# Two layers of cross-attention: earlier loads, maxima further ahead, a later root and sixteen places for probabilities

## The chip, the cores and the metric

The kernel runs on one core of one Trainium2 chip. The metric is the device time in microseconds (us) of one execution. The engines are named as in the profile: PE is the matrix engine (PEld its loading of weights), DVE the vector engine, ACT the scalar engine, POOL the GpSimd engine, SP the engine that issues the DMA transfers here.

## What is computed

Two cross-attentions follow each other on `x` (4 x 256 x 512), both with keys and values from the same context `ctx` (4 x 1601 x 512), 32 heads of 16 numbers each. The first has weights with low-rank additions (rank 16) and 8 key heads shared by 4 query heads each; the second has biases, a mask over the context and a normalisation over the row at the end. Cut to what matters:

```python
lin = lambda x, W, A, B: x @ W + 2.0 * (x @ A @ B)          # layer 1, for q, k, v, o
q, k, v = lin(x, Wq, Aq, Bq), lin(ctx, Wk, Ak, Bk), lin(ctx, Wv, Av, Bv)   # 32 query heads, 8 key heads
x = x + lin(softmax(q @ k.T / 4) @ v, Wo, Ao, Bo)
Q, K, V = x @ Wq.T + bq, ctx @ Wk.T + bk, ctx @ Wv.T + bv                  # layer 2, 32 heads
y = x + softmax(where(mask, Q @ K.T / 4, -inf)) @ V @ Wo.T + bo
out = (y - mean(y)) / sqrt(var(y) + 1e-5) * ln_g + ln_b
```

## The kernel before

**Units.** The attention is cut into 64 units of 4 heads of one batch, 256 queries each: units 0 to 31 are layer 1 (8 for each batch), units 32 to 63 layer 2. The 1601 keys are cut into 13 tiles of 124. For each tile the PE makes scores in two halves (`score`, lines 929 and 934), ACT takes the exponential of each half (line 1028) into one of `PLACES` = 12 places of `p_sb` (two for a tile), and the PE multiplies with the values (`value`, line 952), which sum up in one bank over the 13 tiles. So 26 exponentials make a unit, and those with 113 rows are its last tile's.

**Maxima.** The largest score of each query is needed before its exponentials. So each unit's scores are made a second time, earlier, in 32 chunks of 128 queries by 402 keys (`max`, line 909, into a ring of three banks), and DVE reduces each (line 1130). When the 32 are done, `collect` and `turn m` transpose the maxima, DVE writes them (line 1151), and SP brings them with four DMAs as two extra rows for each half into `q_stack` (line 1398, the "rows" below). Scores wait for these (line 926), so the exponential needs no other subtraction.

**Stacks.** The keys of a unit lie in `k_stack`, in one of three groups. SP loads a group with six DMAs out of `k_dram` (line 1383), and in layer 2 with two more for the mask (line 1389). One group serves two units in layer 1 and one in layer 2. The load for unit u + 2 is issued when unit u is entered; in layer 2 SP waits there until all scores of unit u - 1 are done (line 1373), since they read the group that is overwritten.

**Background.** The keys, values, queries and outputs are products with `ctx_sb`, `xt_sb` and `att_t` (`k`, `v`, `q`, `o`). `ctx_sb` holds the context of one batch in four pieces. When the last user of a piece is done, the next batch's piece is loaded into it (`load ctx`, line 1302), eight batches in all (four for each layer). Keys go back to `k_dram` (`write k`).

**The order** of all this is written out before the kernel is built, by the class `Plan`: it holds rough times of PE, ACT and DVE and picks what comes next. `main` (line 512) takes a `max` first where the maxima are behind a line, which is `LEAD` = 12 chunks ahead of the scores (line 528), then background that has budget, then a score, then a `max` that is not yet due, then a run of values of 4 or 5 tiles (`burst`, line 483). A score is made only while fewer than 6 tiles are without values (`places`, line 525). Maxima may start on unit u + 2 while unit u is scored, if they are behind the line, unit u + 2's stack load has been put into the order and its queries have been turned (`max_open`, line 233). The queries are turned (`turn q`, line 889) at the first run of values that ends over 2 us after unit u is entered (lines 304 and 461). Every engine then runs its part of the list in order, and SP too: what stands in front of a DMA on SP holds it up.

**Prologue.** SP loads the low-rank factors of `k` and `q`, the weights, the context, then rows of ones and zeros for `k_stack` (line 1323) and the mask; the factors of `v`, the write of the keys, the first stack, `wo`, the factors of `o`, the weights of layer 2 and the rest follow in the order of the list. `fold` (lines 823 and 1091) adds the factors' product to the weights.

**Root.** At the end of each batch of layer 2, `sums`, `variance`, `centre`, `inverse` and `normalise` on DVE and `root` on ACT (line 1074) are put one by one between tiles (`norm`, line 589).

Of the kernel before, what the change touches and what calls it, by code (L numbers as in the profile page):

```python
# [22 lines left out]
class Plan:  # L23
# [4 lines left out]
    def __init__(self, B, UB, QT, KT, NT, CT, NC, NM, CHUNKS, LEAD, RING, chunks_of_keys):  # L28
# [25 lines left out]
        self.todo, self.writes = [], []  # L54
# [39 lines left out]
    def read(self):  # L94
# [11 lines left out]
        if kind == "k":  # L106
            self.write_keys(None)
            for c in (2 * name[2], 2 * name[2] + 1):
                self.key_number[name[1], c] = self.keys
                self.split_number["k", name[1], c] = self.splits  # L110
                self.keys += 1
                self.splits += 1
                self.step("read k", name[1], c)
                self.writes.append((self.now + 3, ("write k", name[1], c)))
        elif kind == "v":
            for n in range(len(self.readings(name[2]))):
                self.step("read v", name[1], name[2], n)
        elif kind == "q":
            self.split_number[name] = self.splits
            self.splits += 1  # L120
            self.step("read q", name[1])
        else:
            z = name[1]
            for q in range(self.QT):
                self.step("read o", z, q)
            if z == self.B - 1:
                self.step("load wo1")
            if z >= self.B:
                b = z - self.B
                self.slow += [("sums", b, q) for q in range(self.QT)]  # L130
                self.slow += [("variance", b), ("root", b)]
                self.slow += [("centre", b, r) for r in range(self.QT)] + [("inverse", b)]
                self.slow += [("normalise", b, r) for r in range(self.QT)]
# [37 lines left out]
    def done(self, name):  # L171
        kind, seq = name[0], name[1]
        if kind in "kv":
            z, chunks = self.ctx_of(name)
            for c in chunks:
                self.chunk_product[c] = name
                self.ctx_users[z][c] -= 1
                if self.ctx_users[z][c] == 0 and z + 1 < 2 * self.B:
                    self.ctx_after[z + 1, c] = name
                    self.ctx_now[c], self.ctx_since[c] = z + 1, self.now  # L180
                    self.step("load ctx", z + 1, c)
# [97 lines left out]
    def turn(self, entry):  # L279
# [6 lines left out]
        self.ring(*name)  # L286
        if kind == "turn m" and self.next_stack == name[1] + 2:
# [29 lines left out]
    def prologue(self):  # L317
# [7 lines left out]
        self.step("load w", "wo")  # L325
        self.step("load lora", "o")
# [50 lines left out]
    def ready(self, entry):  # L377
# [10 lines left out]
        if kind in "kv":  # L388
            z, chunks = self.ctx_of(name)
            return all(self.ctx_now[c] == z and (z == 0 or self.ctx_since[c] + 2 <= self.now) for c in chunks)  # L390
# [75 lines left out]
    def load_stack(self):  # L466

        self.step("stack", self.next_stack)
        self.stacked, self.next_stack = self.next_stack, None

    def score(self, s, half):
        u, i = divmod(s, self.NT)
        n = 2 * s + half
        self.enter("half", half, self.score_free[n % 2])
# [6 lines left out]
        self.write_keys(s)  # L481

# [29 lines left out]
    def main(self):  # L512
        NT, CHUNKS = self.NT, self.CHUNKS
        total, s, half, places = self.UNITS * NT, 0, 0, 6
        while self.values_done < total:
# [10 lines left out]
            score_wait = max(0.0, self.score_free[(2 * s + half) % 2] - self.begins("half", half)) if score else None  # L526
# [60 lines left out]
    NORM = {"sums": 950, "variance": 200, "root": 0, "centre": 620, "inverse": 200, "normalise": 620}  # L587
# [8 lines left out]
def cross_attention_pair(nc, x, xT, ctxT, mask, w0, w1, out):  # L596
    B, S, H = x.shape
    T = ctxT.shape[2]
    P = 128
# [29 lines left out]
    LEAD = 12  # L629
    PLACES = 12  # L630
# [40 lines left out]
    with ctx:  # L671
# [40 lines left out]
        lora_a = att_t[0:RANK, :, :].rearrange("p k s -> p (k s)")  # L712
        lora_b = att[0:RANK, :, :].rearrange("p q h -> p (q h)")
# [28 lines left out]
        s_w = {n: sem(f"s_w_{n}") for n in ("a0", "b0", "a1", "b1", "wq", "wk0", "wv0", "wo", "wk1", "wv1", "wq1", "wo1",  # L742
# [6 lines left out]
        s_m = [sem(f"s_m{i}") for i in range(3)]  # L749
# [14 lines left out]
        lora_slot = {"k": 0, "q": 1, "v": 0, "o": 1}  # L764
# [36 lines left out]
        def lora_loaded(e, n):  # L801
            s = lora_slot[n]
            e.wait_ge(s_w[f"a{s}"], 16 if n in "kq" else 32)
            e.wait_ge(s_w[f"b{s}"], 16 if n in "kq" else 32)
# [10 lines left out]
        def tensor(engine):  # L815
            e = Once(engine)
            for kind, *a in steps:
                if kind == "fold":
# [5 lines left out]
                                  lora_a[:, s * H + k * P:s * H + (k + 1) * P], lora_b[:, s * H:s * H + w],  # L824
# [94 lines left out]
                elif kind == "score":  # L919
# [6 lines left out]
                    e.wait_ge(s_m[u % 3], 64 * (u // 3 + 1))  # L926
# [149 lines left out]
        def vector(engine):  # L1076
# [8 lines left out]
            for kind, *a in steps:  # L1085
# [32 lines left out]
                elif kind == "read turn q":  # L1118
# [4 lines left out]
                    if u >= 3:  # L1123
                        e.wait_ge(s_m[u % 3], 64 * (u // 3))
# [21 lines left out]
                elif kind == "read turn m":  # L1146
                    u, = a
                    e.wait_ge(s_made["turn m"], u + 1)
                    if u >= 2:
                        e.wait_ge(s_m[(u - 2) % 3], 64 * ((u - 2) // 3 + 1))  # L1150
# [136 lines left out]
        def sync(engine):  # L1287
            e = Once(engine)

            def load_lora(n):  # L1290
                s = lora_slot[n]
                if n in "vo":
                    e.wait_ge(s_made["fold"], fold_count["k" if n == "v" else "q"])
                engine.dma_start(lora_a[:, s * H:(s + 1) * H], w0[f"A{n}T"]).then_inc(s_w[f"a{s}"], 16)
                engine.dma_start(lora_b[:, s * H:s * H + widths[n]], w0[f"B{n}"]).then_inc(s_w[f"b{s}"], 16)
# [9 lines left out]
            def load_xt(b):  # L1305
                if b >= 2:
# [11 lines left out]
            engine.dma_start(wv0[:, :, :], by_tile(w0["Wv"])).then_inc(s_w["wv0"], 16)  # L1318
            e.wait_ge(s_x_rows, X_ROWS)
# [14 lines left out]
            for kind, *a in steps:  # L1334
                if kind == "load lora":
                    load_lora(a[0])
                elif kind == "load w":
                    engine.dma_start(wo[:, :, :], by_tile(w0["Wo"])).then_inc(s_w["wo"], 16)
# [53 lines left out]
                elif kind == "read turn m":  # L1392
                    u, = a
                    e.wait_ge(s_taken["turn m"], u + 1)
                    for half in range(2):
                        for part in range(2):
                            at, of = 64 * half + XROW + 1 + part, ROWS // 2 * (2 * half + part)
                            engine.dma_start(raw(q_stack[at:at + 1, u % 3, :, :]).rearrange("o j (q n) -> o (j q) n", n=P),
                                             raw(m_turned[of:of + ROWS // 2, u % 2, :])).then_inc(s_m[u % 3], 16)
# [48 lines left out]
```

## Time and profile before

| | us |
|---|---|
| median of 3 runs | 1794.33 |
| lowest, highest | 1787.55, 1794.78 |
| the profiled execution | 1788.64 |
| its span, first to last instruction | 1786.9 |
| PE busy in it | 1696.2 |
| DVE busy | 1256.7 |
| ACT busy | 1022.5 |

The page gives each engine's busy time and its chain of waits; a PE that is busy there is not a PE at its peak, because ends of matmuls are modelled. The PE clock that was granted (PEclk) is a share of 2.4 GHz: 1.00 is 2.4 GHz, 0.50 is 1.2 GHz, and the profile's clock has no other level, so a mean of 0.83 over 20 us is 6.8 us at 1.2 GHz.

### The profile page before, as it was taken

How to read it: one execution, taken by the hardware profiler on the slowest of the kernel's cores; microseconds unless marked ns; L12 is line 12 of the kernel's file. 1: busy time of each engine (PE TensorE's matmuls, PEld its weight loads, DVE VectorE, ACT ScalarE, POOL GpSimd, SP SyncE). 2: the span in 40 equal slices, each digit the busy share in tenths (PEclk: the TensorE clock that was granted, in tenths of full speed). 3: DMA queues.
4: the chain of work that ended last, by engine and by line, in shares of the span. 5: the costliest groups of instructions: out<-in, count | busy, mean ns of one | idle time of the engine just before them, and what ended most of it. 6: DMA issues, size and time to landing. Idle time of an engine off the chain costs nothing.

```text
span 1786.9 us, 43754 instructions
## 1 busy us (share of the span) xinstructions
PE 1696.2 (95%) x18340; PEld 1193.5 (67%) x18340; DVE 1256.7 (70%) x2743; ACT 1022.5 (57%) x1896; POOL 176.3 (10%) x260
## 2 busy tenths in 40 slices
PE   6799999999999999999999999998999989999996
PEld 4566666676656766665667777776777677777663
DVE  2667776777758788776765776776777767777661
ACT  0056665666656666665655655665666656666554
POOL 2010121102120001121201100000000000000000
PEclk9799999999999999999999999999999999999997
DMA  8832335212353222224433444442554245344310
GB/s 203 234 81 48 66 84 151 48 32 72 84 151 66 30 48 62 63 84 125 101 42 77 85 80 106 58 58 42 104 86 57 38 64 118 44 59 58 46 25 13
DMA packets 65029, 138.12 MB, mean 77 GB/s; under 512 B 12540, under 2 KB 49436, under 8 KB 64832
## 3 DMA queue, kind: packets, MB, share of 16 engines
q1 hardware_dynamic: 64832, 135.33, 37.6%
q8 instruction: 144, 2.36, 0.6%
q14 instruction: 53, 0.43, 0.1%
HBM read 97.84 MB, written 34.89 MB: 74 GB/s over the span
## 4 chain that ended last, share of the span: by engine, by line
PE 86%; DMA 5%; DVE 3%; ACT 2%; SPq 2%; issue 1%; POOL 0%; DVEq 0%; ACTq 0%; POOLq 0%
PE value L952 21%; PE ring L909 13%; PE work L840 12%; PE work L860 11%; PE score L934 8%; PE score L929 8%; PE work L885 3%; PE work L990 3%; DMA k_stack<-k_dram 2%; PE ring L897 2%; PE work L868 1%; DVE chunk_max L1130 1%; ACT p_sb L1028 1%; DMA ctx_sb<-ctxT 1%; PE ring L962 1%
## 5 line engine op out<-in xcount | busy, mean ns | idle before, releaser
L1028 ACT ACTIVATE p_sb<-score 124x512 f32<-124x512 f32 (+1 forms) x1664 | 931.8, 598 | 639.8 <-PE score L934 317.7
L1130 DVE TENSOR_REDUCE chunk_max<-ring 128x1 f32<-128x402 f32 x2048 | 1055.8, 569 | 202.3 <-PE ring L909 187.8
L909 PE MATMUL ring<-k_stack,q_stack 64*128 64x402 f32 x2048 | 780.6, 454 | 16.3 <-DMA k_stack<-k_dram 10.5
L952 PE MATMUL value<-p_sb,v_sb 124*32 124x256 f32 x6656 | 422.5, 389 | 0.2 <-ACT p_sb L1028 0.2
L909 PEld LDWEIGHTS ring<-k_stack,q_stack 64*128 64x128 f32 x2048 | 356.9, 188 | 86.4 <-DVE chunk_max L1130 32.3
L934 PE MATMUL score<-q_stack,k_stack 64*124 64x256 f32 (+1 forms) x1664 | 362.3, 324 | 23.8 <-DMA q_stack<-few_rows 15.4
L929 PE MATMUL score<-q_stack,k_stack 64*124 64x512 f32 (+1 forms) x832 | 381.3, 503 | 1.9 <-ACT p_sb L1028 1.5
L860 PE MATMUL work<-wv,ctx_sb 64*124 64x128 f32 x3840 | 371.3, 278 | 3.1 <-issue 1.6
L860 PEld LDWEIGHTS work<-wv,ctx_sb 64*124 64x124 f32 x3840 | 341.2, 185 | 13.3 <-PE work L860 7.1
L840 PE MATMUL work<-ctx_sb,wk 64*128 64x402 f32 x1280 | 309.2, 518 | 6.2 <-DMA ctx_sb<-ctxT 4.9
L952 PEld LDWEIGHTS value<-p_sb,v_sb 124*32 124x32 f32 x6656 | 190.9, 111 | 160.7 <-issue 54.0
L934 PEld LDWEIGHTS score<-q_stack,k_stack 64*124 64x124 f32 (+1 forms) x1664 | 238.9, 184 | 79.6 <-ACT p_sb L1028 32.6
L929 PEld LDWEIGHTS score<-q_stack,k_stack 64*124 64x124 f32 (+1 forms) x832 | 144.3, 183 | 78.7 <-ACT p_sb L1028 42.7
L840 PEld LDWEIGHTS work<-ctx_sb,wk 64*128 64x128 f32 x1280 | 150.4, 189 | 31.0 <-issue 9.4
L1256 POOL CAST k_parts<-full 128x402 fp32r<-128x402 f32 x80 | 41.6, 520 | 634.8 <-ACT full L1039 623.3
L1267 POOL CAST q_nat<-full 128x512 fp32r<-128x512 f32 x32 | 19.7, 617 | 824.5 <-DVE full L1115 666.5
L885 PE MATMUL work<-wq,xt_sb 64*128 64x128 f32 x1024 | 94.3, 290 | 5.3 <-ACT v_sb L1050 2.1
L885 PEld LDWEIGHTS work<-wq,xt_sb 64*128 64x128 f32 x1024 | 81.7, 193 | 16.1 <-PE work L885 6.8
L1125 DVE CAST q_stack<-ring 128x512 fp32r<-128x512 f32 x64 | 44.0, 689 | 50.8 <-PE ring L897 48.5
L990 PE MATMUL work<-wo,att_t 64*128 64x512 f32 x256 | 77.8, 624 | 0.8 <-ACT att_t L1060 0.6
L1258 POOL TENSOR_TENSOR k_parts<-full,k_parts 128x402 fp32r<-128x402 f32 x80 | 77.3, 966 | 6.4
L1050 ACT ACTIVATE v_sb<-work 124x512 f32<-124x512 f32 (+2 forms) x100 | 38.4, 455 | 58.1 <-PE work L860 48.8
(66 smaller groups left out, 553.4 us busy)
## 6 DMA issues: line engine op xcount, KB each, us to landing
k_stack<-k_dram SPq DMA_DIRECT2D x288, 200.1 KB
k_dram<-k_parts SPq DMA_DIRECT2D x60, 402.0 KB, 2.7
ctx_sb<-ctxT SPq DMA_DIRECT2D x24, 992.0 KB, 6.9
k_dram<-k_parts SPq DMA_DIRECT2D x20, 395.0 KB, 3.3
q_stack<-few_rows SPq DMA_DIRECT2D x256, 2.0 KB
wq<-l_Wq SPq DMA_DIRECT2D x2, 1024.0 KB, 12.7
xt_sb<-xT SPq DMA_DIRECT2D x4, 512.0 KB, 13.0
wo<-l_Wo SPq DMA_DIRECT2D x2, 1024.0 KB, 9.0
```

The lines of the kernel that those rows point to most:

```text
L840: done = engine.matmul(work[:, n, 0:MW], w[rows, k, col * P:(col + 1) * P], ctx_sb[rows, k, lo:lo + MW], start=(p == 0), stop=(p == 2 * KT ...
L860: done = engine.matmul(work[0:TT, n, j * P:(j + 1) * P], ctx_sb[rows, k, t0:t0 + TT], w[rows, k, col * P:(col + 1) * P], start=(p == 0), s ...
L885: done = engine.matmul(work[:, n, 0:P], xt_sb[rows, z % 2, k, n * P:(n + 1) * P], wq[rows, k, col * P:(col + 1) * P], start=(p == 0), stop ...
L909: engine.matmul(ring[bank_of["max", u, half, m]][:, 0:MW], q_stack[rows, u % 3, j, q * P:(q + 1) * P], k_stack[rows, 2 * (z % 3) + (u % 2 ...
L929: engine.matmul(score_bank[n % 2][0:tn, :], k_stack[rows, slot + u % 2, t0:t0 + tn], q_stack[rows, u % 3, :, :].rearrange("p j q -> p (j q)"),
L934: done = engine.matmul(score_bank[n % 2][0:tn, j * S:(j + 1) * S], k_stack[rows, slot + j, t0:t0 + tn], q_stack[rows, u % 3, j, :], start= ...
L952: done = engine.matmul(value_bank[32 * j:32 * j + 32, 0:S], v_sb[0:tn, seq % 2, i, head * VW:head * VW + 32], p_sb[0:tn, (2 * n + j % 2) % ...
L990: done = engine.matmul(work[:, n, :], att_t[rows, k, n * P:(n + 1) * P], wo[rows, k, :], start=(p == 0), stop=(p == 2 * KT - 1))
L1028: engine.activation(p_sb[0:tn, n % PLACES, :], score_bank[n % 2][0:tn, :], ACT.Exp, scale=SCALE).then_inc(s_exp, 1)
L1125: engine.tensor_copy(q_stack[:, u % 3, :, :].rearrange("d j q -> d (j q)"), ring[bank_of["turn q", u]][:, :]).then_inc(s_taken["turn q"], 1)
L1130: engine.tensor_reduce(chunk_max[:, u % 2, half, m // NM, m % NM:m % NM + 1], ring[bank_of["max", u, half, m]][:, 0:MW], AX.X, ALU.max)\
L1258: engine.tensor_tensor(dst[:, 1, :], one, dst[:, 0, :], ALU.subtract).then_inc(s_part, 1)
```

## The change

- **Loads.** `wo` and the factors of `o` are loaded right after `wv0`, ahead of the rows for `k_stack`, the mask and all that follows; the factors get a place of their own in the second half of `xt_sb`, whose first load then waits for `fold o`. Pieces of the context are no longer loaded where their last user ends, but at the next score, or behind the stack load if a unit has been entered and its stack load is not yet in the order. Products of a new piece are ready 4 tiles after its load instead of 2.
- **Maxima.** `LEAD` is 20 instead of 12. Scores of unit u are planned no earlier than 4.5 us after `turn m` of u. The four rows have one semaphore for each half instead of one for all, so that the first half's scores wait for two rows.
- **Root.** `centre` comes ahead of `root`, and `inverse` three tiles behind `root`.
- **Places.** `PLACES` is 16 instead of 12, and scores may run 8 tiles ahead of the values instead of 6. Values are still taken in runs of up to 5 tiles.

```diff
@@ Plan.read
-                self.slow += [("variance", b), ("root", b)]
-                self.slow += [("centre", b, r) for r in range(self.QT)] + [("inverse", b)]
+                self.slow += [("variance", b)] + [("centre", b, r) for r in range(self.QT)]
+                self.slow += [("root", b), ("time",), ("time",), ("inverse", b)]
@@ Plan.done
-                    self.ctx_now[c], self.ctx_since[c] = z + 1, self.now
-                    self.step("load ctx", z + 1, c)
+                    self.ctx_now[c], self.ctx_since[c] = z + 1, None
+                    self.ctx_loads.append((z + 1, c))
@@ Plan.turn
+        if kind == "turn m":
+            self.rows_at[name[1]] = max(self.vector_free, end + self.HOP) + 4500
@@ Plan.prologue
-        self.step("load w", "wo")
-        self.step("load lora", "o")
@@ Plan.ready
-            return all(self.ctx_now[c] == z and (z == 0 or self.ctx_since[c] + 2 <= self.now) for c in chunks)
+            return all(self.ctx_now[c] == z and (z == 0 or self.ctx_since[c] is not None and self.ctx_since[c] + 4 <= self.now) for c in chunks)
@@ Plan.load_stack
         self.stacked, self.next_stack = self.next_stack, None
+        self.load_ctx()
+
+    def load_ctx(self):
+        for z, c in self.ctx_loads:
+            self.step("load ctx", z, c)
+            self.ctx_since[c] = self.now
+        self.ctx_loads = []
@@ Plan.score
-        self.enter("half", half, self.score_free[n % 2])
+        self.enter("half", half, max(self.score_free[n % 2], self.rows_at[u]))
...
+        if self.next_stack is None:
+            self.load_ctx()
@@ Plan.main
-        total, s, half, places = self.UNITS * NT, 0, 0, 6
+        total, s, half, places = self.UNITS * NT, 0, 0, 8
...
-            score_wait = max(0.0, self.score_free[(2 * s + half) % 2] - self.begins("half", half)) if score else None
+            score_wait = max(0.0, max(self.score_free[(2 * s + half) % 2], self.rows_at[u]) -
+                             self.begins("half", half)) if score else None
@@ cross_attention_pair
-    LEAD = 12
-    PLACES = 12
+    LEAD = 20
+    PLACES = 16
...
-        lora_a = att_t[0:RANK, :, :].rearrange("p k s -> p (k s)")
-        lora_b = att[0:RANK, :, :].rearrange("p q h -> p (q h)")
+        lora_a = [att_t[0:RANK, 2 * i:2 * i + 2, :].rearrange("p k s -> p (k s)") for i in range(2)]
+        lora_b = [att[0:RANK, i, :] for i in range(2)]
+        lora_a.append(xt_sb[0:RANK, 1, 0:2, :].rearrange("p k s -> p (k s)"))
+        lora_b.append(xt_sb[0:RANK, 1, 2:4, :].rearrange("p k s -> p (k s)"))
...
-        s_m = [sem(f"s_m{i}") for i in range(3)]
+        s_m = [[sem(f"s_m{i}{half}") for half in range(2)] for i in range(3)]
@@ score, in tensor()
-                    e.wait_ge(s_m[u % 3], 64 * (u // 3 + 1))
+                    e.wait_ge(s_m[u % 3][half], 32 * (u // 3 + 1))
@@ load_xt, in sync()
+                if b == 1:
+                    e.wait_ge(s_made["fold"], fold_count["o"])
@@ sync()
             engine.dma_start(wv0[:, :, :], by_tile(w0["Wv"])).then_inc(s_w["wv0"], 16)
+            load_lora("o")
+            engine.dma_start(wo[:, :, :], by_tile(w0["Wo"])).then_inc(s_w["wo"], 16)
             e.wait_ge(s_x_rows, X_ROWS)
...
-                elif kind == "load w":
-                    engine.dma_start(wo[:, :, :], by_tile(w0["Wo"])).then_inc(s_w["wo"], 16)
```

Left out are the same splits of waits on the rows' semaphores at `read turn q` and `read turn m`, the places of the factors in `fold`, and the names of semaphores.

## Rows read from the trace of the kernel before

**Rows 1.** The page: span, and busy us (share) xinstructions of each engine.

```profile
span 1786.9 us, 43754 instructions
PE 1696.2 (95%) x18340; PEld 1193.5 (67%) x18340; DVE 1256.7 (70%) x2743; ACT 1022.5 (57%) x1896; POOL 176.3 (10%) x260
```

**Rows 2.** PE's waits: line waited for: us in total, times, longest us.

```profile
PE score L934 <- DMA q_stack<-few_rows: 15.4, 7, 3.9
PE ring L909 <- DMA k_stack<-k_dram: 10.5, 3, 3.8
PE work L823 <- DMA att<-l_Bo: 10.3, 1, 10.3
PE score L934 <- ACT p_sb L1028: 7.3, 5, 2.5
...
PE ring L909 <- DMA k_stack<-few_rows: 1.6, 1, 1.6
```

**Rows 3.** Stretches: us, busy by engine, then granted clock, DMA share, GB/s.

```profile
300.00:320.00 20.00, 16.20 (x135) 10.25 (x133) 9.27 (x23) 8.19 (x17) 2.93 (x4) 0.83 0.56 92
...
820.00:840.00 20.00, 18.69 (x148) 11.90 (x149) 14.45 (x30) 10.21 (x18) 0.00 (x0) 0.91 0.14 47
900.00:920.00 20.00, 18.39 (x216) 12.96 (x214) 11.07 (x26) 10.68 (x21) 1.26 (x2) 0.93 0.20 31
...
1740.00:1760.00 20.00, 16.49 (x133) 8.75 (x130) 1.27 (x5) 9.99 (x18) 0.00 (x0) 0.83 0.01 1
```

**Rows 4.** Timeline of SP and PE in the prologue: start, us, what, [idle before].

```profile
39.97 2.67 SPq L1383 DMA_DIRECT2D k_stack<-k_dram  x6
...
44.51 0.59 PE L1009 MATMUL ring<-ident,p_sb 13*124 13x13 f32 x4 [1.60 <-DVE p_sb L1098]
55.42 7.16 PE L823 MATMUL work<-att,att_t 16*128 16x512 f32 x8 [10.32 <-DMA att<-l_Bo]
62.51 1.04 PE L909 MATMUL ring<-k_stack,q_stack 64*128 64x402 f32 x3
```

**Rows 5.** Stretches of the prologue, columns as in group 3.

```profile
40.00:50.00 10.00, 3.00 (x22) 2.35 (x20) 4.05 (x10) 0.00 (x0) 1.26 (x2) 0.67 0.95 124
50.00:56.00 6.00, 0.58 (x1) 0.49 (x2) 0.00 (x0) 0.00 (x0) 0.00 (x0) 0.50 1.03 293
```

**Rows 6.** Timeline of SP in unit 0, columns as in group 4.

```profile
82.26 2.60 SPq L1398 DMA_DIRECT2D q_stack<-few_rows  x4
84.90 2.77 SPq L1383 DMA_DIRECT2D k_stack<-k_dram  x6
```

**Rows 7.** Chain that ended last, in unit 0: start us, us, what.

```profile
88.18 12.86 DMA ctx_sb<-ctxT
```

**Rows 8.** Timeline of SP and ACT at the end of unit 7.

```profile
289.51 1.54 SPq L1302 DMA_DIRECT2D ctx_sb<-ctxT  x3
...
291.38 0.60 ACT L1028 ACTIVATE p_sb<-score 113x512 f32<-113x512 f32 x1 [0.41 <-PE score L929]
```

**Rows 9.** Timeline of SP, ACT and PE at the entry of unit 39.

```profile
1116.46 2.64 SPq L1383 DMA_DIRECT2D k_stack<-k_dram  x6
...
1118.48 1.08 ACT L1028 ACTIVATE p_sb<-score 124x512 f32<-124x512 f32 x2 [0.51 <-PE score L934]
...
1119.32 0.66 PE L897 MATMUL ring<-ident,q_nat 128*128 128x128 f32 x4
...
1124.42 1.09 ACT L1028 ACTIVATE p_sb<-score 124x512 f32<-124x512 f32 x2 [0.16 <-PE score L934]
```

**Rows 10.** The last stretch of that stack's load, columns as in group 3.

```profile
1126.00:1128.00 2.00, 2.00 (x32) 1.16 (x26) 0.30 (x2) 0.00 (x0) 0.00 (x0) 1.00 0.19 24
```

**Rows 11.** Timeline of PE and ACT in unit 40.

```profile
1146.80 2.27 ACT L1028 ACTIVATE p_sb<-score 124x512 f32<-124x512 f32 x4 [0.28 <-PE score L934]
...
1150.66 0.66 PE L897 MATMUL ring<-ident,q_nat 128*128 128x128 f32 x4
```

**Rows 12.** ACT's waits: the longest of line 1028, columns as in group 2.

```profile
ACT p_sb L1028 <- PE score L934: 317.7, 342, 7.3
```

**Rows 13.** Timeline of ACT at the first root.

```profile
1221.12 1.28 ACT L1074 ACT_TABLE_LOAD   x1
1222.42 0.20 ACT L1074 ACTIVATE rstd<-rstd 128x2 f32<-128x2 f32 x1
```

More of the change, by code:

```diff
@@ L53, in __init__ @@
         self.ctx_now, self.ctx_since, self.chunk_product = [0] * NC, [0] * NC, [None] * NC
-        self.todo, self.writes = [], []
+        self.rows_at = {}
+        self.todo, self.writes, self.ctx_loads = [], [], []
         self.stacked, self.next_stack = 1, None
@@ L585, in main @@
         assert not self.todo and self.current is None
-    NORM = {"sums": 950, "variance": 200, "root": 0, "centre": 620, "inverse": 200, "normalise": 620}
+    NORM = {"sums": 950, "variance": 200, "root": 0, "time": 0, "centre": 620, "inverse": 200, "normalise": 620}
     def norm(self):
@@ L740, in cross_attention_pair @@
         s_x_rows = sem("s_x_rows")
-        s_w = {n: sem(f"s_w_{n}") for n in ("a0", "b0", "a1", "b1", "wq", "wk0", "wv0", "wo", "wk1", "wv1", "wq1", "wo1",
+        s_w = {n: sem(f"s_w_{n}") for n in ("a0", "b0", "a1", "b1", "a2", "b2", "wq", "wk0", "wv0", "wo", "wk1", "wv1", "wq1", "wo1",
                                             "rows", "cols", "mask", "x")}
@@ L763, in cross_attention_pair @@
         widths = {"k": NKV * HD, "v": NKV * HD, "q": H, "o": H}
-        lora_slot = {"k": 0, "q": 1, "v": 0, "o": 1}
+        lora_slot = {"k": 0, "q": 1, "v": 0, "o": 2}
         folded = {"k": wk0, "q": wq, "v": wv0, "o": wo}
@@ L802, in lora_loaded @@
             s = lora_slot[n]
-            e.wait_ge(s_w[f"a{s}"], 16 if n in "kq" else 32)
-            e.wait_ge(s_w[f"b{s}"], 16 if n in "kq" else 32)
+            e.wait_ge(s_w[f"a{s}"], 32 if n == "v" else 16)
+            e.wait_ge(s_w[f"b{s}"], 32 if n == "v" else 16)
             e.wait_ge(s_w[{"k": "wk0", "q": "wq", "v": "wv0", "o": "wo"}[n]], 16)
@@ L823, in tensor @@
                     engine.matmul(work[:, bank_of["fold", n, k], 0:w],
[L824 removed]
+                                  lora_a[s][:, k * P:(k + 1) * P], lora_b[s][:, 0:w],
                                   start=True, stop=True).then_inc(s_made["fold"], 1)
@@ L1123, in vector @@
                     if u >= 3:
-                        e.wait_ge(s_m[u % 3], 64 * (u // 3))
+                        for half in range(2):
+                            e.wait_ge(s_m[u % 3][half], 32 * (u // 3))
                     engine.tensor_copy(q_stack[:, u % 3, :, :].rearrange("d j q -> d (j q)"),
@@ L1149, in vector @@
                     if u >= 2:
-                        e.wait_ge(s_m[(u - 2) % 3], 64 * ((u - 2) // 3 + 1))
+                        for half in range(2):
+                            e.wait_ge(s_m[(u - 2) % 3][half], 32 * ((u - 2) // 3 + 1))
                     engine.tensor_copy(m_turned[:, u % 2, :], ring[bank_of["turn m", u]][0:2 * ROWS, 0:P])\
@@ L1291, in load_lora @@
                 s = lora_slot[n]
[L1292 to L1295, printed above, removed]
+                if n == "v":
+                    e.wait_ge(s_made["fold"], fold_count["k"])
+                engine.dma_start(lora_a[s], w0[f"A{n}T"]).then_inc(s_w[f"a{s}"], 16)
+                engine.dma_start(lora_b[s][:, 0:widths[n]], w0[f"B{n}"]).then_inc(s_w[f"b{s}"], 16)
             def load_ctx(z, c):
@@ L1398, in sync @@
                             engine.dma_start(raw(q_stack[at:at + 1, u % 3, :, :]).rearrange("o j (q n) -> o (j q) n", n=P),
-                                             raw(m_turned[of:of + ROWS // 2, u % 2, :])).then_inc(s_m[u % 3], 16)
+                                             raw(m_turned[of:of + ROWS // 2, u % 2, :])).then_inc(s_m[u % 3][half], 16)
                 elif kind == "normalise":
```

## The prediction

> **What bounds the kernel now.** I read the page first, then PE's waits, then the clock by stretches, then the order of work at three places. PE is busy 1696 of 1787 us [rows 1], so what is to be had is in PE's idle time and in its clock. The waits of PE show where: 15.4 us in seven waits for the rows of the maxima, 10.5 us in three for a stack, 10.3 us in one for the factor Bo, 7.3 us in five for an exponential [rows 2]. The stretches show a second price: after four of the seven row waits and after all three stack waits the granted clock fell to 1.2 GHz for a while. A mean of 0.83 over 20 us is 6.8 us at 1.2 GHz, in which PE does 3.4 us of work. The three stretches at stack waits (0.83, 0.83, 0.91) lose 8.6 us, the four at row waits (0.93 and three times 0.83) 11.6 us; the first and last of each stand in [rows 3]. So a wait of 3 us costs some 4.7 to 6.4 us.
>
> **Loads, prologue.** PE turns the mask at 44.51, then waits 10.32 us for Bo, runs `fold o` for 7.16 us and starts the first maxima at 62.51 [rows 4]. With `wo` and the factors loaded early that wait goes. What is late next is the first stack. It is issued at 39.97 [rows 4], and the DMA engines move 124 GB/s up to 50 us and 293 after it [rows 5]: the stack's long rows are the slow part, so it lands at about 50. `wo` with two factors is 1.1 MB, 3.7 us at 293 GB/s; SP now passes it ahead of the ones, the mask, the factors of `v`, the key writes and that stack, so all these move by up to 3.7 us, and the stack to about 53. `fold o` ends by then (45.1 + 7.2, still at 1.2 GHz). Maxima start at 53 instead of 62.5: 9.5 us gained, 7 at least.
>
> **Loads, context.** I expect this to be given back in unit 0. Before, the first two pieces of the next context were issued at 75.8 and later used without a wait. Now they go behind the rows and the stack. In the new times the rows are issued at about 73 instead of 82.26 and the stack at 75.5 instead of 84.90 [rows 6], the pieces at 78.5. Two pieces behind a stack took 12.86 us after the last issue [rows 7], so they land at 91.5. The first product of the new keys is due for use four tiles into unit 0, at some 82 (scores from 76.5, 1.1 us of ACT for a tile's two halves [rows 9], and some maxima between). That is a new PE wait of up to 9.5 us; it is nothing if the order has other work to put there. I take 9.5, because the plan has budget left for that product and takes it before scores. Prologue and unit 0 together: 0, from -9.5 to +5 with a slow clock behind the wait.
> The three stack waits in layer 1 come from context pieces issued ahead of a stack on SP. At unit 8 three pieces were issued at 289.51, before ACT had the last tile of unit 7 at 291.38 [rows 8]. The new rule holds a piece back to the next score unless a unit has been entered; a score still follows there, so the pieces stay ahead of the stack. I leave these 10.5 us and their 8.6 us of clock where they are (-19 to +10). The wait of `xt` for `fold o` delays nothing: batch 1's queries come 8 units later.
>
> **Maxima, what they save.** With the line 8 chunks further ahead, `turn m` of a unit comes a quarter of a unit earlier, some 6 us, where the seven waits were at most 3.9 us [rows 2]. All seven go: -15.4 and -11.6 of clock, -27. The split semaphore and the 4.5 us in the plan act on the same waits and add nothing.
>
> **Maxima, what they cost.** This decides the sign. The line lets maxima of unit u + 2 begin when LEAD + 32 s / 13 passes 32: with 12 that is 8.1 tiles into unit u, with 20 it is 4.9. The first such maximum needs the stack of u + 2, which in layer 2 cannot be issued before the last score of unit u - 1. At unit 39 SP issues it at 1116.46 and the fifth tile's exponentials begin at 1124.42 [rows 9], its scores half a us before, at about 1124. The load is done only at the end of the stretch from 1126 to 1128, with a DMA share of 0.19 left [rows 10]; I take 1127.3. At 8.1 tiles that is no wait; at 4.9 PE, which runs in order, would stand for 3.3 us, and values and scores behind the maximum with it. One thing holds the maximum back: the queries of u + 2 must have been turned. At unit 39 they were, at 1119.32 [rows 9]. At unit 40 they are turned behind the run of five values, at 1150.66, after the fifth tile's exponentials in the four that begin at 1146.80 [rows 11]; then the maximum comes at about 1152 and finds its stack. Reading all 32 stacks of layer 2 in this way, 14 follow unit 39's pattern (first unit 30, last unit 59). Twelve of them would wait 1.5 to 3.5 us, 2.7 in the mean. The bounds: none, if in the new order the turn always comes behind the values, and 49 us, the sum over all 32, with 7.2 and 4.8 us for the late stacks at units 33 and 35. I take twelve: 32 us, and 20 us of clock (twelve times 1.7 us, as after the 3.05 us wait of the 0.91 stretch [rows 3]), so +52. With 49 us and as much clock it would be +85.
>
> **Root.** A root puts 2.8 us on ACT: two table loads of 1.28 and 0.20 for the root [rows 13]. They stay, two tiles later; PE waited 2 to 2.5 us behind each of the three inside the loop, a part of the 7.3 [rows 2]. I take 0; -9 if other work covers them all, +3 if later is worse. The Trainium skill, ScalarE: Activation LUTs, section What ACT_TABLE_LOAD costs, gives 1283 ns for a load and some 1380 ns more for draining. The load agrees with the trace, the drain is not seen: the root follows 0.02 us behind the load. By that page the three would hold 16 us instead of 8.4, and the bound for the gain would be twice as large.
>
> **Places.** ACT's waits at line 1028 name scores only [rows 12]; no row names values, so no exponential waited for a place. In the order of before only 30 of 1664 halves are scored with five tiles open, where six was the limit. More room is worth 0 here; I allow -15 for better runs of values and +5. The Trainium skill, Perfetto Trace Analysis, section Identifying the Most-Contended Engine, says that the same gap repeating on the busiest engine can mean too few buffers; here that fits the three stack groups, which the change leaves, and not the places.
>
> **The sum.** Against the profiled 1788.6: prologue and unit 0 0, rows -27, stacks +52, root and places 0: 1813.6. The profiled run lies 0.3% under the median of 1794.3 and in the range of the three; I forecast 1814.
>
> **The rivals.** (a) Faster: the turn of the queries falls behind the run of values nearly everywhere, as at unit 40, so the early line finds its stacks. It decides at a turn later than the fifth tile's scores. Then 1788.6 - 27 = 1761, and 1752 if unit 0 keeps its 9.5. For it: 18 of 32 units are so now. Against: the turn hangs on a run that ends 2 us into the unit, which the change leaves alone. (b) Balance: five or six waits, 22 to 26 us, against 27: about 1788. (c) The full bill, 49 us of waits and the clock with them: 1788.6 - 27 + 85 = 1847. (d) Places and root help as well as (a): 1735; against it speak [rows 12]. That the loads don't do what they say is in the forecast already, at unit 8.
>
> **How the numbers follow.** Forecast 0.40, (a) 0.30, (b) 0.13, (c) 0.10, (d) 0.07. About 0.5% is what a measurement can tell from no change, 9 us here. Faster 0.37, same 0.13, slower 0.50. The range leaves out (d) and the upper part of (c): 1748 to 1848; the forecast's own is 1800 to 1835.
>
> **What would show it.** Right: no waits of score for few_rows in the list of PE's waits; L823 no longer waiting for Bo and the first maxima at 53; a wait of `work` for `ctxT` in unit 0; waits of line 909's `ring` for k_dram or few_rows of over 30 us in more than ten places, most of them 6 to 9 us after a layer 2 unit's start. Wrong: if those stay at three or four, (a) holds and the order of turns has moved; if the runs of values grow longer or ACT's idle time shrinks much, the places were worth something.

## The result and the profile after

The changed kernel takes 1830.82 us (median of 4 runs, 1828.55 to 1836.1); the kernel before, beside it, 1794.55 us. The ratio is 1.0212, with a 95% interval of 1.0175 to 1.0249: it is slower. The profiled execution took 1830.73 us, 42.1 us more than that of before.

The page of the changed kernel: span, then busy time of each engine.

```profile
span 1828.9 us, 43842 instructions
PE 1703.5 (93%) x18340; PEld 1204.3 (66%) x18340; DVE 1254.8 (69%) x2743; ACT 1021.1 (56%) x1896; POOL 176.0 (10%) x260
```

Against [rows 1] PE has 7.3 us more of busy time and 34.7 us more of idle time (1828.9 - 1703.5 = 125.4, before 90.7). So PE stands, and the list of its waits in the changed kernel tells where:

```profile
PE ring L923 <- DMA k_stack<-few_rows: 53.9, 20, 8.9
PE work L854 <- DMA ctx_sb<-ctxT: 13.2, 2, 10.1
PE ring L923 <- DMA k_stack<-k_dram: 12.5, 3, 5.8
PE score L948 <- ACT p_sb L1042: 9.7, 9, 2.7
```

Against [rows 2] the row waits (15.4 us) and the wait for Bo (10.3 us) are gone, and 20 waits of the maxima (line 923, before 909) for a stack of layer 2 have come; two of them, 4.8 us, stand in units 30 and 31 already. `few_rows` there are the mask's two rows, which SP issues right behind the six key loads of a stack. Two of these waits in PE's timeline, with SP's issues ahead of them; the number in brackets is the idle time:

```profile
956.06 2.91 SPq L1401 DMA_DIRECT2D k_stack<-k_dram  x6
959.01 1.23 SPq L1407 DMA_DIRECT2D k_stack<-few_rows  x2
...
969.00 0.67 PE L923 MATMUL ring<-k_stack,q_stack 64*128 64x402 f32 x1 [3.81 <-DMA k_stack<-few_rows]
```

```profile
1294.67 0.95 SPq L1318 DMA_DIRECT2D ctx_sb<-ctxT  x2
1295.66 2.98 SPq L1401 DMA_DIRECT2D k_stack<-k_dram  x6
1298.68 1.23 SPq L1407 DMA_DIRECT2D k_stack<-few_rows  x2
...
1312.43 0.67 PE L923 MATMUL ring<-k_stack,q_stack 64*128 64x402 f32 x1 [8.86 <-DMA k_stack<-few_rows]
```

The first stack is issued 2 us into unit 33. The second, at unit 45, has two pieces of the context ahead of it on SP, and PE stands 8.86 us. Three stretches of 20 us around such waits (us, busy time by engine, then granted clock, DMA share, GB/s) show the second price, a PE at 1.2 GHz around and behind the wait:

```profile
960.00:980.00 20.00, 16.18 (x197) 12.57 (x194) 8.33 (x22) 7.02 (x14) 0.00 (x0) 0.83 0.36 44
1302.00:1322.00 20.00, 11.14 (x114) 7.50 (x111) 7.16 (x19) 5.38 (x10) 0.00 (x0) 0.74 0.42 57
1630.00:1650.00 20.00, 16.66 (x181) 12.13 (x179) 12.42 (x29) 9.22 (x18) 0.00 (x0) 0.91 0.36 49
```

The start of each unit, read from the first exponential in ACT's timeline, cuts the 42.0 us of span: the first exponential comes at 79.85 us (6.8 earlier than before), unit 1 begins at 124.8 (4.4 later), layer 2 at 924.8 instead of 917.4 (3.0 more in units 1 to 31). Layer 2, up to the last exponential, lasts 888 us instead of 853 (35.4 more), and the end is 0.7 us shorter. The row that begins unit 1:

```profile
124.77 1.08 ACT L1042 ACTIVATE p_sb<-score 124x512 f32<-124x512 f32 x2 [1.35 <-PE score L943]
```

### The profile page after: what moved, and what is told of

Its sections match the earlier page's. It is cut to its first block, busy times and chain, and to the rows that moved or that the text cites. A ratio compares the mean times of both kernels' runs of the same rounds, so it can differ in the third digit from the quotient of the medians.

```text
span 1828.9 us, 43842 instructions
## 1 busy us (share of the span) xinstructions
PE 1703.5 (93%) x18340; PEld 1204.3 (66%) x18340; DVE 1254.8 (69%) x2743; ACT 1021.1 (56%) x1896; POOL 176.0 (10%) x260
## 4 chain that ended last, share of the span: by engine, by line
PE 75%; DMA 13%; SPq 6%; DVE 2%; ACT 2%; issue 1%; POOL 0%; DVEq 0%; POOLq 0%; ACTq 0%
PE value L966 19%; PE ring L923 12%; PE work L854 11%; DMA k_stack<-few_rows 9%; PE work L874 9%; PE score L943 7%; PE score L948 6%; SPq L1401 3%; PE work L899 3%; PE work L1004 2%; DMA k_stack<-k_dram 2%; PE work L882 2%; DVE chunk_max L1145 1%; PE ring L911 1%; PE ring L976 1%
## 5 line engine op out<-in xcount | busy, mean ns | idle before, releaser
L923 PE MATMUL ring<-k_stack,q_stack 64*128 64x402 f32 x2048 | 782.7, 458 | 71.2 <-DMA k_stack<-few_rows 53.9
L923 PEld LDWEIGHTS ring<-k_stack,q_stack 64*128 64x128 f32 x2048 | 352.5, 187 | 156.4 <-issue 92.0
L966 PE MATMUL value<-p_sb,v_sb 124*32 124x256 f32 x6656 | 434.7, 397 | 0.1
L874 PE MATMUL work<-wv,ctx_sb 64*124 64x128 f32 x3840 | 378.0, 278 | 0.8
L943 PE MATMUL score<-q_stack,k_stack 64*124 64x512 f32 (+1 forms) x832 | 371.3, 497 | 1.6 <-ACT p_sb L1042 0.8
L948 PE MATMUL score<-q_stack,k_stack 64*124 64x256 f32 (+1 forms) x1664 | 356.4, 319 | 9.9 <-ACT p_sb L1042 9.7
L854 PE MATMUL work<-ctx_sb,wk 64*128 64x402 f32 x1280 | 305.4, 517 | 14.5 <-DMA ctx_sb<-ctxT 13.2
L966 PEld LDWEIGHTS value<-p_sb,v_sb 124*32 124x32 f32 x6656 | 194.9, 113 | 168.4 <-issue 63.9
L899 PE MATMUL work<-wq,xt_sb 64*128 64x128 f32 x1024 | 90.5, 291 | 5.2 <-ACT v_sb L1064 1.7
L1174 DVE COPY o_sb<-value 128x256 f32<-128x256 f32 x64 | 27.1, 423 | 63.1 <-PE value L966 63.1
```

Of the source, the lines that this page charges most:

```text
L854: done = engine.matmul(work[:, n, 0:MW], w[rows, k, col * P:(col + 1) * P], ctx_sb[rows, k, lo:lo + MW], start=(p == 0), stop=(p == 2 * KT ...
L874: done = engine.matmul(work[0:TT, n, j * P:(j + 1) * P], ctx_sb[rows, k, t0:t0 + TT], w[rows, k, col * P:(col + 1) * P], start=(p == 0), s ...
L899: done = engine.matmul(work[:, n, 0:P], xt_sb[rows, z % 2, k, n * P:(n + 1) * P], wq[rows, k, col * P:(col + 1) * P], start=(p == 0), stop ...
L923: engine.matmul(ring[bank_of["max", u, half, m]][:, 0:MW], q_stack[rows, u % 3, j, q * P:(q + 1) * P], k_stack[rows, 2 * (z % 3) + (u % 2 ...
L943: engine.matmul(score_bank[n % 2][0:tn, :], k_stack[rows, slot + u % 2, t0:t0 + tn], q_stack[rows, u % 3, :, :].rearrange("p j q -> p (j q)"),
L948: done = engine.matmul(score_bank[n % 2][0:tn, j * S:(j + 1) * S], k_stack[rows, slot + j, t0:t0 + tn], q_stack[rows, u % 3, j, :], start= ...
```

## The experiments

The theory: what costs is PE standing in layer 2 for stacks that the maxima want earlier than they land, since the line was moved from 12 to 20 chunks. The rivals: the new order costs by itself (with longer stretches of one kind of work), the new rule for the context costs, or the places do. All kernels in one table; "stacks" are PE's waits of the maxima for `k_stack`, "rows" those of the scores for `q_stack`, and the clock is the mean granted over the span. Each ratio is against the kernel before, run on the same chip: it took 1789.4 us beside e1 to e4, 1793.0 beside e5 to e8 and 1790.1 beside e9 to e12, and differences of medians between these groups are good to a few us only.

| kernel | median us | ratio, 95% | span | PE busy | stacks | rows | clock |
|---|---|---|---|---|---|---|---|
| before | 1794.55 | | 1786.9 | 1696.2 | 12.1 | 15.4 | 0.972 |
| after (line 20) | 1830.82 | 1.0212 (1.0175 to 1.0249) | 1828.9 | 1703.5 | 66.4 | 0 | 0.963 |
| e1, line 12 | 1757.59 | 0.9846 (0.9805 to 0.9887) | 1752.7 | 1681.1 | 7.7 | 1.4 | 0.981 |
| e2, before with line 20 | 1844.94 | 1.0317 (1.0288 to 1.0346) | 1842.4 | 1700.2 | 78.0 | 0 | 0.964 |
| e3, gate | 1785.98 | 0.9980 (0.9964 to 0.9997) | 1783.1 | 1691.3 | 33.1 | 0 | 0.974 |
| e4, twelve places | 1834.46 | 1.0256 (1.0228 to 1.0285) | 1833.9 | 1706.9 | 66.6 | 0 | 0.960 |
| e5, no key loads in layer 2 | 1755.25 | 0.9800 (0.9757 to 0.9843) | 1753.3 | 1679.1 | 13.0 | 0 | 0.978 |
| e6, line 12, context rule of before | 1750.23 | 0.9774 (0.9732 to 0.9817) | 1747.7 | 1684.8 | 9.9 | 1.1 | 0.981 |
| e7, line 12, twelve places | 1761.34 | 0.9848 (0.9796 to 0.9900) | 1755.0 | 1684.9 | 9.0 | 0 | 0.979 |
| e8, before with the due time | 1759.66 | 0.9819 (0.9771 to 0.9868) | 1759.2 | 1689.3 | 9.9 | 0 | 0.978 |
| e9, e6 with line 16 | 1783.04 | 0.9965 (0.9939 to 0.9990) | 1782.7 | 1700.4 | 25.7 | 0 | 0.973 |
| e10, e6 with line 8 | 1773.88 | 0.9925 (0.9897 to 0.9952) | 1770.9 | 1705.1 | 4.0 | 1.3 | 0.985 |
| e11, line 12, no due time | 1778.71 | 0.9943 (0.9920 to 0.9966) | 1772.4 | 1689.8 | 12.2 | 9.0 | 0.972 |
| e12, e6 with the root of before | 1752.09 | 0.9824 (0.9777 to 0.9870) | 1744.0 | 1681.4 | 9.4 | 1.1 | 0.984 |

One sum over the traces helps to read the table. Reckon that PE does half as much at 1.2 GHz as at 2.4, and take from its busy time half of what lies in stretches at 1.2 GHz. By this estimate 1655 us are left in the changed kernel and 1659 in the one before, 1652 to 1660 in all kernels of the table but e10, which has 1686. So over the whole span the kernels differ in PE's idle time and its clock, and only e10 differs in how its matmuls lie side by side.

**e1: the line back to 12.**

```diff
-    LEAD = 20
+    LEAD = 12
```

> The changed kernel with the line of the maxima put back from 20 to 12 chunks ahead; all else of the change stays. Theory (the extra time is PE standing for stacks that the maxima want some 4.9 tiles into a unit, 53.9 us in 20 waits in the changed kernel's profile, and the clock behind them): the waits for k_stack fall from 66 us to 10 to 20 us, and the time falls from 1831 to 1775 to 1800; a few row waits may come back. Rival (the new order of values, scores and products costs by itself, and the stack waits only stand where PE would be late anyway): the stack waits fall as well, but the time stays within 10 us of 1831. Rival (the context rule, with its four tiles of delay, is what costs): within 10 us of 1831, too.

1757.59 us: better than the theory's range, and 73 us from the changed kernel. One number holds the whole loss, and without it the change is a gain of 1.5%. The stack waits went from 66.4 to 7.7 us. Of the 76.2 us of span, 55.7 are in layer 2 and 16.7 in units 1 to 31, where the stack waits fell from 17.3 to 4.4 us.

**e2: the line alone in the kernel before.** The diff is `LEAD = 20` in the old kernel.

> The kernel before with the line of the maxima 20 instead of 12 chunks ahead, and nothing else of the change. Theory (the line alone makes the loss): the seven row waits go, waits for k_stack of 40 to 70 us in 15 to 25 places come, and the time is 1815 to 1845 against 1794.5 before. Rival (the line is harmless, and the rest of the change, loads and places, makes the loss): 1765 to 1795.

1844.94 us, 3.2% slower than before, at the upper end of the range. Its waits (lines of before):

```profile
PE ring L909 <- DMA k_stack<-few_rows: 50.9, 20, 6.7
PE ring L909 <- DMA k_stack<-k_dram: 27.1, 5, 6.8
```

The row waits are all gone here too, so the line does remove them, at the price of 78 us of stack waits. In layer 1 the stacks wait longer than in the changed kernel (27.1 against 12.5).

**e3: the line at 20, with a gate at the stack.**

```diff
@@ Plan.max_open
-            unit - self.max_at[1 - half] // (self.CHUNKS // 2) < 2
+            unit - self.max_at[1 - half] // (self.CHUNKS // 2) < 2 and self.begins("half", half) >= self.stack_at.get(unit, 0.0)
@@ Plan.load_stack
+        self.stack_at[self.next_stack] = max(self.free) + 11000
```

> The changed kernel, its line at 20, but the planner begins the maxima of a unit only 11 us of planned time after it has issued that unit's stack load. Theory (the cost is the wait for the stack and not the early line in itself): the waits for k_stack fall to under 20 us, no row waits, time 1760 to 1790, under the 1794.5 of before. Rival (the new order costs by itself): within 10 us of 1831. If the maxima come too late for their rows, waits of score for the rows come back, 10 to 20 us, and the time is 1790 to 1810.

1785.98 us, in the theory's range: 45 us of the 73 come back with the line still at 20. The stack waits did not fall under 20 us, as was expected, but to 33.1, of which 19.5 in 16 places in layer 2: 11 us in the plan's times is a little short of the landing. The time moves with the waits, again.

**e4: twelve places.** In the changed kernel, `PLACES` 12 and six open tiles.

> The changed kernel with twelve places for the probabilities, and the six open tiles that go with them, as before the change; all else of the change stays. Theory (places are worth nothing here): within 6 us of the changed kernel's 1831. Rival (places help by longer runs of values, and hide part of the loss): 1840 to 1855. Rival (places let the order move work so that the maxima come early): 1800 to 1820.

1834.46 us, 3.6 us from the changed kernel. The intervals of the two ratios overlap. Places don't show in the sum, though they move the order: units 1 to 31 take 792 us instead of 800, layer 2 902 instead of 888.

**e5: the same order, without the loads that PE waits for.**

```diff
-                    for r, part in KPARTS:
+                    for r, part in KPARTS if u < L0 else ():
```

> The changed kernel, its line at 20 and its order of instructions as they were, with the six key loads of every layer 2 stack left out (the mask rows are still loaded and waited for; so layer 2's scores and maxima work on old keys, that part of the computation is left out). Theory (PE stands for the landing of the stacks): layer 2's 53.9 us of stack waits go to under 5 us, the three layer 1 waits and the 10 us context wait stay, and the time falls from 1831 by 65 to 85 us to 1745 to 1766. Rival (the order costs by itself, and the waits only stand where PE would be late for another reason): the waits go but other waits of PE take their place, and the time stays over 1800.

1755.25 us: 75.6 us less than the changed kernel, with every matmul in the same order. The list of PE's waits in layer 2 (the stretch from 900 us on) begins with

```profile
PE score L948 <- ACT p_sb L1042: 9.7, 9, 2.7
PE ring L923 <- DVE q_stack L1140: 2.3, 3, 0.8
```

and no other wait has come up in place of the stacks. Layer 2 as one stretch, of e5 and then of the changed kernel (columns as above):

```profile
919.00:1737.00 818.00, 799.59 (x9979) 612.18 (x9969) 592.15 (x1314) 506.80 (x947) 43.79 (x67) 0.99 0.07 22
```

```profile
925.00:1813.00 888.00, 823.09 (x9989) 619.52 (x9981) 593.49 (x1314) 507.74 (x948) 43.84 (x67) 0.97 0.37 62
```

(The count of landings that PE waits for is lowered by the loads left out.) Of the 70 us, 46.5 are idle time ((888 - 823.1) - (818 - 799.6)) and 23.5 are busy time, the same matmuls at a lower clock and in another overlap; by the trace's clock records some 20 of these are the clock. This settles that the waits for the stacks are the cause and the rival of the order is not. With the keys gone the DMA share also falls from 0.37 to 0.07, which this run can't separate from the waits; e1 and e3, with all loads in place, speak for the waits.

**e6: line 12 and the context loaded as before.** In `done` and `ready` the old lines for `ctx_since` come back.

> The changed kernel with the line at 12 and, beside it, the rule for loading the context as before the change (a piece is loaded as soon as its last product is planned, and is due two tiles later). Theory (held back, the context's pieces cost unit 0 a 9.4 us wait and some slow clock, 17 us at 1.2 GHz around it): that wait falls under 4 us and unit 1 starts 7 to 11 us earlier than the 120.4 us of the kernel with the line at 12, so 1747 to 1752 against its 1757.6, if the three layer 1 stack waits stay small. Rival (the delay of the context is what made the layer 1 stack waits small, 4.4 us against 10.5 before): these come back, 10 to 14 us with 8 us of clock, and the time is 1757 to 1770.

1750.23 us, the best of all. The wait for the context in unit 0 is 2.86 us instead of 9.39 in e1, and unit 1 begins at 112.7 instead of 120.4. From its list of waits:

```profile
...
PE ring L923 <- DMA k_stack<-few_rows: 7.0, 2, 5.2
PE work L854 <- DMA ctx_sb<-ctxT: 5.3, 2, 2.9
...
PE ring L923 <- DMA k_stack<-k_dram: 2.9, 2, 1.6
```

The layer 1 stack waits stay small, so the delay of the context is not what made them small. The medians of e1 and e6 differ by 7.4 us and their intervals overlap a little; that the held-back context costs in unit 0 is shown by the trace.

**e7: line 12, twelve places.**

> The changed kernel with the line at 12 and with twelve places and six open tiles, as before the change. Theory (places are worth nothing, the rows' due time in the plan is what makes the kernel with the line at 12 faster than the one before): 1752 to 1763, as with sixteen places (1757.6). Rival (the places give the gain): 1775 to 1790, near the 1789.4 of before.

1761.34 us, with the ratio of e1 (0.9848 and 0.9846). Places are worth nothing with this line either, in the sum: against e1 units 1 to 31 take 12 us more (795.6 against 783.3) and layer 2 takes 11 less (821.6 against 832.7). In e4 the two shifts had the opposite signs. So a shift of 8 to 13 us in one layer comes with a mere change of the order, and can't be put to one cause by a single pair of runs.

**e8: the due time of the rows alone, in the kernel before.**

```diff
@@ Plan.turn
+        if kind == "turn m":
+            self.rows_at[name[1]] = max(self.vector_free, end + self.HOP) + 4500
@@ Plan.score
-        self.enter("half", half, self.score_free[n % 2])
+        self.enter("half", half, max(self.score_free[n % 2], self.rows_at[u]))
@@ Plan.main
-            score_wait = max(0.0, self.score_free[(2 * s + half) % 2] - self.begins("half", half)) if score else None
+            score_wait = max(0.0, max(self.score_free[(2 * s + half) % 2], self.rows_at[u]) -
+                             self.begins("half", half)) if score else None
```

> The kernel before, with one part of the change alone: the planner holds a unit's scores back until 4.5 us after the rows of its maxima were turned, and puts other work there. Line 12, twelve places, all loads and the root as before. Theory A (this due time alone removes the seven row waits): 15.4 us of waits fall to under 3 us, the time falls by 15 to 27 us to 1762 to 1775, and the wait for Bo of 10.3 us stays. Theory B, that of the prediction (the due time adds nothing; only the line takes the row waits away): 5 or more row waits stay and the time is 1784 to 1795.

1759.66 us, a gain of 1.8%, 2 us better than theory A's range. Theory A holds and the prediction's view falls. Where [rows 2] began with seven row waits, no row wait is in the list, and the waits for Bo and for stacks are about what they were:

```profile
PE work L827 <- DMA att<-l_Bo: 9.7, 1, 9.7
PE ring L913 <- DMA k_stack<-k_dram: 8.9, 3, 4.1
PE score L938 <- ACT p_sb L1032: 8.6, 7, 2.5
```

**e9 and e10: the line at 16 and at 8**, in e6.

> The changed kernel with the context rule of before and the line at 16 instead of 20: the next unit but one may begin its maxima 6.5 tiles into a unit (20: 4.9 tiles, 12: 8.1). Theory (what decides is the first maximum against the landing of the stack, 8 to 11 us into a unit): the first maximum now falls at about 10 to 12 us, after most landings, so waits for few_rows are 0 to 15 us and the time is 1750 to 1770, near the 1750.2 of line 12 and far from the 1831 of line 20. Rival (the loss grows evenly with the line): half way, 1780 to 1795.

> The same with the line at 8: the maxima begin 9.8 tiles into a unit. Theory: the stack waits that line 12 still has in layer 2 (7.0 us in two) vanish, and since the due time of the rows puts other work ahead of a unit's first scores, no row waits over 1 us come in their place: 1740 to 1752. Rival (the plan runs out of work to put there, and the rows come 4 tiles, some 7 us, later): 10 to 30 us of row waits, 1765 to 1795.

Both missed. At 16 the time is 1783.04 us, half way, as the rival said, and the waits in layer 2 are

```profile
PE ring L923 <- DMA k_stack<-few_rows: 18.7, 6, 4.4
```

So there is no safe side right behind the mean landing. At 949 us, for one, PE stands 4.42 us, in unit 33; that wait ends 16 us after the unit's first exponential, where the theory had the load landed at 8 to 11. The stacks that land late are the first to be waited for, and the loss grows with the line: 7.0 us in 2 waits, 18.7 in 6, 53.9 in 20 at lines of 12, 16 and 20 (the last with the new rule for the context; with that rule line 12, e1, has 3.3 in one).

At 8 the waits of layer 2 are gone, as the theory said, and the mean clock is the highest of all, but the time is 1773.88 us. The loss is in PE's busy time, in neither theory. Layer 1 of e6 and then of e10:

```profile
113.00:897.00 784.00, 775.60 (x7683) 521.11 (x7682) 592.58 (x1295) 489.77 (x905) 117.08 (x163) 1.00 0.33 76
```

```profile
117.00:916.00 799.00, 788.22 (x7672) 524.22 (x7671) 592.39 (x1294) 489.94 (x905) 116.78 (x163) 1.00 0.33 75
```

As many matmuls at the same clock keep PE busy 12.6 us longer. Over the whole span the busy times of the eleven largest groups of matmuls sum to less than in e6 (2844 against 2873 us) and yet cover more time (1705 against 1685), so fewer of them run side by side. Which pairs are lost, and why in this order, was not tried.

**e11: line 12 without the due time.** The three places of e8's diff are taken out of the changed kernel with line 12.

> The changed kernel with the line at 12, all loads and places as changed, but without the due time of the rows in the plan. Theory (the due time is what takes the row waits away, the line is not needed for it): five or more row waits, 10 to 20 us, come back, and the time is 1780 to 1795 against 1757.6 with the due time. Rival (places, split semaphores or loads take them away as well): 1752 to 1765.

1778.71 us, 1 us under the theory's range. Seven row waits come back, 9.0 us in all (up to 2.7), 1 us short of what was expected, with the clock of 0.972 as before. The stack waits are 4.5 us over e1's as well, so not all of the 21 us is the rows'. So the due time is needed with this line; loads, places and the split semaphore don't replace it.

**e12: the root ahead of the centring.** In e6, the three lines of `read` are as before the change.

> The kernel with the line at 12 and the context rule of before (1750.2), and in it the root ahead of the four steps of centring, as before the change, instead of behind them. Theory (the root's place is worth nothing: PE waits 2.1 to 2.5 us behind each of the three, wherever they stand): within 5 us of 1750, waits of score for ACT 8 to 10 us. Rival (the new place hides the table loads): three waits of over 2 us more than now, and 1756 or more.

1752.09 us, 1.9 from e6. PE waits behind the roots at other lines now (4.8 us at the values, 5.0 at the scores, 9.8 together against 9.3), for the same two table loads. In the changed kernel the first root looked like this, in ACT's timeline:

```profile
1242.53 1.28 ACT L1088 ACT_TABLE_LOAD   x1
1243.83 0.20 ACT L1088 ACTIVATE rstd<-rstd 128x2 f32<-128x2 f32 x1
1244.05 1.28 ACT L1042 ACT_TABLE_LOAD   x1
1245.34 1.09 ACT L1042 ACTIVATE p_sb<-score 124x512 f32<-124x512 f32 x2
```

It holds ACT for 2.81 us, as in [rows 13], with 0.02 us between each step and the next.

## Why the prediction came out as it did

The forecast was 1814, slower by 19 us; 1830.8 was measured, in the range. Sign and mechanism were right, the size of the main term was too small, and one step had the right effect for an incomplete reason. In spans the sum had 25 us (52 for the stacks less 27 for the rows), and 42.0 came. e5 splits them: it is 75.6 us under the changed kernel, where the sum had 52, and 33.6 us under the kernel before, where the sum had 27. The two misses, 23.6 and 6.6 us, partly cancel, so by luck the time lies nearer to the forecast than the main term does.

**Prologue: right, and a little short.** The wait for Bo is gone. The first maxima came at 55.39, not at 53, since the turn of the mask moved from 44.51 [rows 4] to 47.72 and `fold o` stands behind it:

```profile
47.72 0.59 PE L1023 MATMUL ring<-ident,p_sb 13*124 13x13 f32 x4 [1.60 <-DVE p_sb L1112]
48.16 7.17 PE L837 MATMUL work<-xt_sb 16*128 16x512 f32 x8
55.39 1.01 PE L923 MATMUL ring<-k_stack,q_stack 64*128 64x402 f32 x3
```

The prediction had moved SP's loads, the mask's among them, by 3.7 us, but left the turn where it was and let `fold o` run from 45.1. Gained were 7.1 us, against 9.5 forecast with a bound of 7.

**Context in unit 0: the wait right, the balance 4 us off.** The pieces were issued at 80.53 (forecast 78.5), and the wait came where it was expected, 10.09 us against 9.5:

```profile
80.53 2.14 SPq L1318 DMA_DIRECT2D ctx_sb<-ctxT  x4
...
94.66 1.71 PE L854 MATMUL work<-ctx_sb,wk 64*128 64x402 f32 x4 [10.09 <-DMA ctx_sb<-ctxT]
```

```profile
84.00:104.00 20.00, 9.91 (x43) 6.43 (x43) 5.32 (x11) 0.83 (x2) 0.00 (x0) 0.58 0.68 186
```

At a clock of 0.58, 17 of these 20 us are at 1.2 GHz. Unit 1 begins 4.4 us late, within the bound of 5, where the value taken was 0.

**Layer 1's stacks: as forecast in the changed kernel**, three waits, 12.5 us against 10.5. They aren't fixed, though: e1 and e6 have 4.4 and 2.9 us of them, by other orders of the same work.

**Maxima, what they save: the effect right, the reason incomplete.** All row waits went. The step that failed is the sentence that the 4.5 us in the plan, the due time of the rows, "add nothing". The prediction took them for a second lock on a door that the line had closed. In truth the due time alone closes it (e8): scores that would wait are put off in the plan, behind other work, with no stack wanted earlier. And the line alone closes it too (e2), while with neither the waits stay (before, e11). e8 gains 27.7 us of span, and that this is the 27 that the prediction gave to the line is partly chance: 20.0 of it are in layer 2, with whose first scores the row waits begin, 7 less than the rows' price, and 7.7 come before layer 2, where no row wait stood; both differences are within the shifts that a mere change of the order brings (e4, e7). e5, with neither row nor stack waits in layer 2, needs 819 us there, up to the last exponential, where the kernel before needed 853 and e8 needs 833. The 14 us between e8 and e5 come from the rest of the order or from the missing load traffic; no run parts them, but e7, with all loads, needs 822.

**Maxima, what they cost: the mechanism right, the size some 23 us short.** Twelve waits of 1.5 to 3.5 us were forecast. For the stacks of layer 2 there are twelve of over 2 us, of 2.34 to 8.86 us, 46.5 in all, with eight others of at most 1.4 us beside them. Nine of the twelve begin 6.3 to 8.0 us into a unit, as forecast. (The prediction doesn't name its twelve units, so that the count agrees may be chance in part.) But their mean is 3.9 us and not 2.7. The largest, 8.86 us at unit 45, stands behind two pieces of the context that were issued just ahead of the stack, which the prediction had seen in layer 1 [rows 8] and not carried into layer 2: it ends 16.8 us after the stack's issue at 1295.66. The other eleven have a mean of 3.4 us, and they end 11.7 to 13.0 us after the issue, 12.2 in the mean, where the prediction took a landing 10.8 us after it (1116.46 to 1127.3 [rows 9, rows 10]). So the landing was put 1.4 us too early, which is more than the 0.7 us by which these waits exceed the forecast's. The clock was at 1.2 GHz for 58 us around the twelve, 10 of them inside the waits, where they cost nothing; the other 48 are a loss of 24 us where 20 were taken. By e5 the stacks cost 75 us, 70 in layer 2 and 4.8 in units 1 to 31, where the sum had 52 and the bound 85.

**Root and places: right, nothing in the sum** (e12; e4 and e7). What the prediction takes from the Trainium skill, Perfetto Trace Analysis, on a gap that repeats, stands in that page's section Optimization Strategy. Here four places fewer or more made no difference that shows: 1834.5 against 1830.8 us, and 1761.3 against 1757.6.

**Rivals.** Rival (a), that the turn of the queries falls late and the early line finds its stacks, didn't come: 20 of layer 2's stacks were waited for. Its time, 1752 to 1761, is about what the change gives with line 12 (1757.6), since there the row waits are 1.4 us and only one stack of layer 2 is waited for (3.3 us). What the prediction didn't see is that the two could be had apart.

## What to carry to other kernels

When an order runs ahead to remove a wait, ask what it then wants earlier, and when that lands: here 15.4 us of row waits were exchanged for 54 us of stack waits. First try to put the waiting work off in the plan by the time that its input needs (one due time, 33 us gained), before moving its whole chain forward (the line alone, 55 us lost). And price a wait of a few us on the bounding engine with the slower clock around it: in layer 2, 46.5 us of idle time came with 23.5 us of slower work.

## What was not expected of the hardware

In the changed kernel the granted clock fell around each of the twelve waits for a stack of layer 2 from 2.34 us up and around none of those up to 1.4 us, and was at 1.2 GHz for 3.4 to 10.2 us (the last at the 8.86 us wait, a clock of 0.74 over 20 us). It is no rule of the length alone: in e11 a stack wait of 3.13 us at 957 us went without, and in e6 one of 1.85 us at 1002 us had 3.4 us at 1.2 GHz.

The kernel with the least stack waits is not the fastest. Line 8 had a clock of 0.985 and 4.0 us of them, and its PE was busy 20 us longer than that of e6, because fewer matmuls ran side by side. The page's busy time shows such a loss only beside the sum of its groups.
